# The edge-weight multiply of the second layer's window stage, done on ScalarE in place of VectorE

### What does this kernel compute?

```python
# layer 1: an MLP over the edges, added to x by src          -> x1
h = jnp.maximum(_layernorm(x), 0.0)
# layer 2 (this case)
row, col = (edge_index[0], edge_index[1])
msgs = edge_weight[:, None] * h[row]
agg = jax.ops.segment_sum(msgs, col, num_segments=x.shape[0])
x = x + (agg @ W.T + b)                                       # -> x2
# layer 3: GCN (x3), layer 4: plain sum, matmul, relu (out)
```

### Which lines change?

VectorE no longer waits for `xn` and no longer writes `xw`. ScalarE, after the three activations that write a turn's `xn`, waits for them and writes `xw` with three more activations (copy, scaled by a column of weights), one per tile of 128x128. Its earlier wait on `xw_ready` goes; a wait on `w_x2.summed` takes its place ahead of the multiply. ScalarE does this for the turn one step behind the newest; VectorE did it for the turn two steps behind.

```diff
@@ VectorE, w_x2_step
                 if two:
                     one_hot(w_x2, two)
-                    dve.wait_ge(wag.xn_ready, two.n + 1)
-                    weight = win(win_w, two).rearrange("p (s a) -> p s a", a=1).to_broadcast([128, TILES, 128])
-                    V.tensor_tensor(xw[:, two.slot(), 0:TILES, :], xn2(two)[:, 0:TILES, :], weight, ALU.mult).then_inc(xw_ready, 1)
                 if at(5):
                     x2_scale(at(5))
@@ ScalarE, w_x2_step
                 if at(1):
 
-                    wait_past(act, xw_ready, at(1).n - 1)
-                    normalise(wag, at(1), TILES, ACT.Relu, xn2(at(1)), rows4(at(1)))
+                    t = at(1)
+                    normalise(wag, t, TILES, ACT.Relu, xn2(t), rows4(t))
+                    wait_past(act, w_x2.summed, t.n - 1)
+                    act.wait_ge(wag.xn_ready, t.n + 1)
+                    for s in range(TILES):
+                        ins = S.activation(xw[:, t.slot(), s, :], xn2(t)[:, s, :], ACT.Copy, scale=win(win_w, t)[:, s:s + 1])
+                    ins.then_inc(xw_ready, 1)
                 if at(6):
                     h2_out(w_x2, at(6))
```

### What did one profiled run look like?

How to read it: one execution, slowest core, us unless ns; L and a number is a source line. 1 busy time by engine, 2 the same in 40 slices (tenths; PEclk the granted TensorE clock), 3 DMA queues, 4 the chain that set the end, 5 groups by cost and what they waited for, 6 DMA issues and landing times.

```text
span 6608.9 us, 121117 instructions
## 1 busy us (share of the span) xinstructions
PE 5466.3 (83%) x32564; PEld 4240.7 (64%) x32564; DVE 4661.0 (71%) x16048; ACT 2672.6 (40%) x6665; POOL 3839.0 (58%) x3601
## 2 busy tenths in 40 slices
PE   0388888888887999999899999999997777767777
PEld 0256555555555666666677777777776667656666
DVE  7244444444446999999777777777776888878888
ACT  0233333333333666666422222222222333368777
POOL 1577777777775444444433333333325777767776
PEclk9988888888888999999999999999999999989999
DMA  9533333333334555555422222222225777756666
GB/s 210 171 67 65 65 65 65 65 65 65 66 66 98 165 163 166 165 163 166 134 82 80 83 82 80 83 81 81 83 76 171 243 244 245 242 166 183 182 181 173
DMA packets 571151, 841.65 MB, mean 127 GB/s; under 512 B 177675, under 2 KB 255929, under 8 KB 570297
## 3 DMA queue, kind: packets, MB, share of 16 engines
q1 hardware_dynamic: 411846, 557.30, 27.1%
q0 software_dynamic: 158336, 232.35, 17.2%
q10 hardware_dynamic: 915, 51.38, 2.3%
HBM read 555.73 MB, written 336.12 MB: 135 GB/s over the span
## 4 chain that ended last, share of the span: by engine, by line
PE 34%; POOL 20%; issue 17%; DVE 17%; DMA 9%; ACT 2%; DVEq 1%; POOLq 0%; SPq 0%; ACTq 0%
PE bank L1526 11%; PE bank L1531 10%; POOL x L627 8%; POOL rows L615 7%; POOL rows L659 5%; PE bank_pair L1598 4%; DMA rows<-x,wgidx 3%; DMA x<-mout,sidx 2%; DVE eq L1056 2%; DVE stats L798 2%; DVE nstats L798 2%; DMA rows<-z,wgidx 2%; PE bank L1637 2%; PE bank L1566 2%; DVE nt L1090 2%
## 5 line engine op out<-in xcount | busy, mean ns | idle before, releaser
L659 POOL DMA_INDIRECT rows<-x,wgidx x1176 | 1162.7, 989 | 785.4 <-ACT xn L1226 456.8
L659 POOL DMA_INDIRECT rows<-h,wgidx x588 | 589.5, 1003 | 1138.5 <-DVE wgidx L1043 972.3
L1056 DVE TENSOR_SCALAR eq<-node_no,win_key 128x512 fp32r<-128x512 f32 x2352 | 1011.8, 485 | 13.1 <-PE bank_pair L1591 6.6
L615 POOL DMA_INDIRECT rows<-in_x_dram,gidx x784 | 775.6, 989 | 285.7 <-issue 223.5
L798 DVE BATCH_NORM_STATS2 stats<-rows 128x6 f32<-128x128 f32 x1960 | 426.3, 280 | 596.5 <-DMA rows<-in_x_dram,gidx 534.2
L1591 PE MATMUL bank_pair<-rows,eq 128*128 128x128 f32 x4704 | 582.5, 282 | 222.7 <-DMA rows<-z,wgidx 125.2
L659 POOL DMA_INDIRECT rows<-z,wgidx x588 | 612.5, 1042 | 250.3 <-issue 163.1
L1526 PE MATMUL bank<-gw,nhid 128*128 128x128 f32 x6272 | 732.6, 275 | 1.8 <-issue 1.8
L627 POOL DMA_INDIRECT x<-mout,sidx x392 | 639.4, 1631 | 137.5 <-issue 117.9
L1526 PEld LDWEIGHTS bank<-gw,nhid 128*128 128x128 f32 x6272 | 715.8, 192 | 3.0 <-issue 3.0
L1591 PEld LDWEIGHTS bank_pair<-rows,eq 128*128 128x128 f32 x4704 | 550.0, 195 | 255.1 <-issue 254.1
(11 more groups left out here) (155 smaller groups left out, 10965.0 us busy)
## 6 DMA issues: line engine op xcount, KB each, us to landing
na<-x SPq DMA_DIRECT2D x392, 256.0 KB, 3.1
x<-nt SPq DMA_DIRECT2D x196, 256.0 KB
h<-no SPq DMA_DIRECT2D x196, 256.0 KB
na<-h SPq DMA_DIRECT2D x196, 256.0 KB, 3.0
z<-no SPq DMA_DIRECT2D x196, 256.0 KB
na<-z SPq DMA_DIRECT2D x196, 256.0 KB, 2.7
nb<-x SPq DMA_DIRECT2D x196, 256.0 KB, 3.4
x<-no SPq DMA_DIRECT2D x196, 256.0 KB
```

The lines of the kernel that those rows point to most:

```text
L615: pool.indirect_dma_start(rows[:, new.slot(), s, :], None, of, bass.IndirectOffsetOnAxis(ap=gidx[:, new.slot(), s:s + 1], axis=0))\
L659: pool.indirect_dma_start(rows4(t)[:, s, :], None, of, bass.IndirectOffsetOnAxis(ap=wgidx[:, t.slot(4), s:s + 1], axis=0))\
L1056: ins = V.tensor_scalar(eq[:, t.slot(), s, :].bitcast(F32R), node_no[:, :], win(win_key, t)[:, s:s + 1], None, ALU.is_equal)
```

### What were the times without the change?

| | |
|---|---|
| time, median of 3 runs | 6614.52 us (6612.17 to 6618.0) |
| time of the profiled execution | 6610.73 us |
| span of the profiled execution | 6608.9 us |
| PE (TensorE) busy over the span | 5466.3 us, 83% |
| DVE (VectorE) busy over the span | 4661.0 us, 71% |
| ACT (ScalarE) busy over the span | 2672.6 us, 40% |
| POOL (GpSimd) busy over the span | 3839.0 us, 58% |
| first to last start of the weight multiply (VectorE, line 1081) | 2064.4 to 3222.8 us, 196 times |

### What was expected?

The prediction took VectorE to bound the x2 stage's 196 turns, then TensorE at 5.52 us; at 5.58 us a turn, 0.36 us saved times 196 is about 70 us, giving 6545 us, range 6522 to 6595.

### Did it help?

Change in run time: -1.5%.

| | before | after |
|---|---|---|
| median | 6615.14 us (6612.17 to 6618.0) | 6515.75 us (6507.73 to 6522.48) |
| span of the profiled execution | 6608.9 us | 6505.8 us |
| DVE busy | 4661.0 us | 4569.9 us |
| ACT busy | 2672.6 us | 2866.4 us |
| PE busy | 5466.3 us | 5427.8 us |

The ratio is 0.9849, 95% interval 0.9832 to 0.9866: 99.4 us less. The forecast was 6545 us, range 6522 to 6595. The direction was right; the gain was 99 us, not 70, and the time lies 6 us under the range.

What follows compares the result with a forecast made beforehand.

Steps and rivals of the forecast that it cites:

- VectorE closed the loop before: x2 stage: VectorE, busy 5.47 us of a 5.97 us turn, is never idle ahead of its multiply; TensorE waits 0.45 us.
- its turn of about 5.4 us without the multiply: x2 stage: VectorE without the 0.55 us multiply is busy 4.9 us, plus 0.4 to 0.5 us of gaps.
- ScalarE's part would be free: x2 stage: three copies and a wait, 3.75 + 1.25 + 0.2 = 5.2 us, fit in ScalarE's 2.2 us idle a turn.
- The case that the forecast named against itself: x2 stage: ScalarE becomes the limit through 0.65 us copies or late roots, 6.1 us a turn, about 6645 us; slower: 0.06.
- TensorE would then be the limit at 5.52 us a turn: x2 stage: TensorE has its operands before it is free, so its busy time of 5.52 us sets the turn.
- The allowance for three engines not meshing: x2 stage: engines at 5.2, 5.4 and 5.5 us won't mesh perfectly, so a turn is taken as 5.58 us.

### Why the forecast had the right sign and too small a gain

The main cause of the 99 us is that each of the 196 turns of the x2 stage was as long as VectorE's own queue of instructions, and the change took the 0.55 us multiply out of it: a turn went from 5.95 to 5.44 us. VectorE's busy time fell by 0.47 us a turn and its idle time by 0.06 us; the rest of the 0.55 us went into other instructions of VectorE that became longer. With a VectorE multiply of the same size put back that nothing waits for and that needs nothing, and the ScalarE multiply kept, the kernel was back at 0.9991 of the time before (0.9981 to 1.0001). That is shown. GpSimd, whose part was not tested by a run of its own, is no likely limit: it was busy 2.9 us a turn before and after, and stood idle mostly until ScalarE had written its rows.

**That VectorE closed the loop before** was right, and so was its turn of about 5.4 us without the multiply. It never stood idle ahead of the multiply. Giving TensorE three more matmuls a turn in the kernel before left the time unchanged (0.9999).

**That ScalarE's part would be free** was right. With the multiply left out altogether the ratio is 0.9847, the same as with it on ScalarE (0.9849 and 0.9839). One size was off: the three copies were taken at the 1.25 us of the three normalising activations and took 0.99 us. The Trainium skill ("ScalarE: Activation LUTs", section on what ACT_TABLE_LOAD costs) says that each operand given as a column adds about 93 ns to an activation. The trace agrees: the normalising ones have two such operands and a median near 480 ns, the copies have one and a median of 386 ns. Being off the path, the difference moved nothing. The case that the forecast named against itself, a copy of 0.65 us that makes ScalarE the limit, did not arise for the same reason (its own terms, 3.75 + 3 x 0.65 + 0.2, give 5.9 us a turn and not the 6.1 us that it put there).

**That TensorE would then be the limit at 5.52 us a turn, and 5.58 us with some loss,** is the step that failed. With VectorE's queue shortened further (two one-hot tiles for three) and TensorE's work as it was, a turn took 5.29 us with TensorE busy 99.7% of the time. So what the forecast took for TensorE's limit was 0.23 us too high, and it capped the gain at 0.36 us a turn where 0.51 us was collected. With 5.29 us in its place the forecast's own 5.4 us for VectorE would have been the longest, and the same sum, 5.4 + 0.06 us, gives 94 us saved and about 6520 us (an estimate from these numbers). The error was to take an engine's busy time for its need while it was waiting. The timeline shows how they differ. Before, at the end of a turn:

```profile
2611.39 0.19 PEld L1560 LDWEIGHTS bank<-bias_split,ones 128*128 128x128 f32 x1
2611.42 0.31 PE L1560 MATMUL bank<-bias_split,ones 128*128 128x128 f32 x1
...
2611.95 0.19 PEld L1566 LDWEIGHTS bank<-eq,xw 128*128 128x128 f32 x1 [0.37 <-issue]
2611.98 0.67 PE L1566 MATMUL bank<-eq,xw 128*128 128x512 f32 x1 [0.26 <-issue]
```

And after:

```profile
2609.00 0.19 PEld L1562 LDWEIGHTS bank<-bias_split,ones 128*128 128x128 f32 x1
2609.03 0.31 PE L1562 MATMUL bank<-bias_split,ones 128*128 128x128 f32 x1
...
2609.11 0.30 PEld L1568 LDWEIGHTS bank<-eq,xw 128*128 128x128 f32 x2
2609.17 2.79 PE L1568 MATMUL bank<-eq,xw 128*128 128x512 f32 x6
```

From the last matmul's start to the next turn's first is 0.56 us before and 0.14 us after. The wait was thus 0.42 us in this turn, but only 0.26 us of it is shown as idle: the other 0.16 us is the tail of the last matmul, which the next one covers when nothing has to be waited for. Over the turns from 2300 to 3100 us these starts are 0.75 us apart on average before and 0.31 us after, while the idle time shown is 0.45 and 0.10 us: the hidden part averages 0.09 us. The Trainium skill ("Perfetto Trace Analysis", Identifying the Most-Contended Engine) says that matmul busy time is not a good measure of how close TensorE is to its roofline, because pipelined instructions look smaller in the trace. The trace agrees in that the overlap changes the busy time: it fell from 5.52 to 5.34 us a turn with the same instructions, in part by this and in part by the clock.

Another part of the 0.23 us goes with the clock. Two windows of the kernel before:

```profile
2390.00:2420.00 30.00, 27.52 (x155) 19.83 (x153) 27.96 (x138) 19.42 (x58) 14.37 (x15) 1.00 0.55 178
2420.00:2450.00 30.00, 28.31 (x150) 19.98 (x150) 27.08 (x134) 18.48 (x56) 14.41 (x15) 0.94 0.52 157
```

In some windows the granted clock is 1.00, in others it reads 0.94, which is a stretch of 3.4 us at 1.2 in place of 2.4 GHz; the trace has 13 such falls in this stage before and 1 after, and in such a window TensorE is busier and does less. In the 171 turns of before that no fall touches TensorE is busy 5.42 us on average, so the falls account for about 0.1 us of the 5.52 us.

I can't say how much of the 99 us the falls are worth, but the trace bounds it. A turn is the time that VectorE is busy and the time that it is idle. If a slower TensorE doesn't lengthen VectorE's own instructions, a fall can cost a turn only by VectorE's idle time, and that fell by 0.06 us a turn in all, 12 us in 196 turns. With 9 falls in place of 13 (three matmuls a turn added to the kernel before) and with 22 falls (the multiply put back on VectorE) the time was that of the kernel before. No run had VectorE's old load without the falls.

**The allowance for three engines not meshing,** 0.06 us on top of the longest, was of about the right size, but for another reason. The turn after, 5.42 us from addition to addition on VectorE, stands 0.09 us above what VectorE's queue took by itself (5.33 us, with TensorE's counting cut) and 0.13 us above what TensorE took (5.29 us). But VectorE hardly waited for the others; its own instructions were longer. The gain was bounded by VectorE's queue, still the longest.

### What carries over to other kernels?

When one engine's queue sets the length of a pipelined turn, moving an instruction off it is worth nearly the instruction's whole time, until the next engine's real need is reached, and the other engine may take it over at no cost as long as it still waits somewhere. Take that need from a turn in which the engine doesn't wait, from start to start of its records, and not from its busy time in turns where it does: the unhidden tails and the stretches at the slower clock counted as busy here. To tell a queue's load from its order, put the instruction back with nobody waiting for it.

### What did the runs show of the hardware?

- TensorE's busy time per turn for the same instructions was 5.52 us when it waited 0.45 us a turn, 5.34 us when it waited 0.10, and 5.27 us (747.6 us in 750 us of 5.29 us turns) when it hardly waited.
- The granted clock did not simply follow idle time: with TensorE idle 8% of the stage it read 0.98 and fell 13 times, with the multiply put back on VectorE (6% idle) 0.96 and 22 times, with three matmuls a turn added to the kernel before (3% idle) 0.99 and 9 times, but with eight of twelve counting matmuls cut and TensorE idle 15% it stayed at 1.00. Each fall lasted 3.4 us.
- The same small instruction of VectorE took different times in different kernels: the write of 128x3 indices 171 ns on average with TensorE's counting cut, 185 ns in the kernel before and 240 ns in the changed one. Together with smaller changes of the same kind (the means and variances of the window's rows, 155 and 172 ns each) that is the 0.1 us a turn between the first and the last. The cause was not tested.
